# The last two layers of a four-layer graph network: dense float32 weights exchanged for two 8-bit masks by the sign of s+d

### What is the reference?

```python
Wh = h @ W
s, d = Wh @ a[:F, 0], Wh @ a[F:, 0]
e = leaky_relu(s[:, None] + d[None, :], slope)   # 0.2, 0.2, 0.01
attention = softmax(where(adj > 0, e, very_negative), axis=1)
x = layernorm(x + elu(attention @ Wh))
```

### What does the change do?

In `al` 1 and 2 no float32 block is made. With c the layer's shift, exp(leaky_relu(s+d)) is exp(s+d) where s+d is positive and exp(slope*(s+d)) where it is negative; both are products of a factor of i and a factor of j. ScalarE takes the sign of s[i]+d[j] as signed bytes (1 or 255), 128x1024 at a time; VectorE ands these bytes with the adjacency, whose ones are the byte 0x38 (1.0 as an 8-bit float), in 32-bit words: the mask of the negative edges. The exclusive-or of this mask with the adjacency is the mask of the positive ones, also on VectorE. The values times each of the two factors of j are cut into three bfloat16 pieces (3 x 65 = 195 columns), and TensorE multiplies 128x128 bytes of a mask, as the stationary side, with the 195 columns. The sums come out with rows i on the partitions; VectorE adds the three pieces (`pair_dve`), applies the factor of i to one of the two sums and adds them (`rows_dve`). s is spread along the free axis by TensorE's transpose of a broadcast column (`spread_pe`). The adjacency's way back from layer 1 moves from ScalarE to VectorE, on 32-bit words (`show_dve`). The layer norm's addition of epsilon moves from GpSimd to VectorE, and its four subtract-and-multiply operations become one subtraction and one product. Each engine's order of work in the last two layers is written out by hand, as the beginnings of two of them below show.

```diff
+    ONES8 = 0x38383838
+    MINUS8 = 0xB8B8B8B8 - 2 ** 32
+    PIECES = 3
+    HIGHEST = 1.1420073898156842e26
+    UNITS = NT
+    PAIRS = NT // 2
...
+        adj_words = adj[:, :, :, :].bitcast(I32)
+
+        def masks_in(region, dt):
+            flat = prob[:, region].rearrange("p t i -> p (t i)").bitcast(dt)
+            return flat.rearrange("p (g t i) -> p g t i", g=NG, t=NT)
+
+        def room(region, first, words):
+            return prob[:, region].rearrange("p t i -> p (t i)")[:, first:first + words]
+
+        signs = masks_in(1, I8)
+        mask = [masks_in(1, F8), masks_in(2, F8)]
+        mask_words = [masks_in(1, I32), masks_in(2, I32)]
+        PW = 2 * PIECES * FV
+        pieces = room(0, 0, NT * PW).bitcast(BF16).rearrange("p (l t m k f) -> p l t m k f", l=2, t=NT, m=2, k=PIECES)
+        scaled = room(0, NT * PW, 2 * GT * 2 * FV).rearrange("p (b t m f) -> p b t m f", b=2, t=GT, m=2)
+        sums = room(3, 0, 2 * GT * 2 * FV).rearrange("p (b t m f) -> p b t m f", b=2, t=GT, m=2)
...
+        def pair_sums(n):
+            first = (2, 4, 0)[n % 3]
+            return psum[:, first:first + 2, :].rearrange("p t (m c) -> p t m c", m=2)[:, :, :, 0:PIECES * FV]
+
+        def unit(words, u):
+            half, jp = divmod(u, UNITS // 2)
+            return words[:, 2 * half:2 * half + 2, 2 * jp:2 * jp + 2, :]
...
+        def norm_pool(pool, layer, g):
+
+            i = norm_at(layer, g)
+            pool.wait_ge(v_ready, i - NG + 1)
+            pool.tensor_tensor(rstd[:, i % 2, 0, :], v[:, i % 2, 0, :], powers[:, 0, :], ALU.pow).then_inc(rstd_ready, 1)
+
+        def last_piece(engine, al, g):
+
+            k = (al - 1) * NG + g
+            engine.wait_ge(piece1_ready, k + 1)
+            engine.tensor_tensor(pieces[:, al - 1, tiles(g), :, 2, :], scaled[:, g % 2],
+                                 pieces[:, al - 1, tiles(g), :, 1, :], ALU.subtract).then_inc(val_ready, 1)
...
-            with pool.Fori(0, 3 * NG // 2) as two:
-                for b in range(2):
-                    pool.wait_ge(mv_ready, two * 2 + (NG + b + 1))
-                    pool.tensor_tensor(v[:, b, 0, :], mv[:, b, :, 1], powers[:, 2, :], ALU.add).then_inc(v_ready, 1)
-                    pool.wait_ge(v_ready, two * 2 + (b + 1))
-                    pool.tensor_tensor(rstd[:, b, 0, :], v[:, b, 0, :], powers[:, 0, :], ALU.pow).then_inc(rstd_ready, 1)
+            norm_pool(pool, 1, 0)
+            norm_pool(pool, 1, 1)
+            last_piece(pool, 1, 0)
...
+        def scales_act(act, al, g):
+
+            k = (al - 1) * NG + g
+            act.wait_ge(shift_ready, 3 + 4 * (NL - 1))
+            act.wait_ge(sd_ready, k + 1)
+            if k > 1:
+                act.wait_ge(val_ready, NG + k - 1)
+            else:
+                act.wait_ge(va_done, 3 * NG + 1)
+            d = sd[:, al - 1, tiles(g), 1]
+            act.activation(scaled[:, g % 2, :, 0, F], d, ACT.Exp, bias=shift[:, al, 3:4], scale=slopes[al])
+            act.activation(scaled[:, g % 2, :, 1, F], d, ACT.Exp, bias=shift[:, al, 4:5],
+                           scale=1.0).then_inc(weight_ready, 1)
+            act.activation(c0[:, al - 1, tiles(g)], sd[:, al - 1, tiles(g), 0], ACT.Exp, bias=shift[:, al, 2:3],
+                           scale=slopes[al] - 1.0).then_inc(c0_ready, 1)
...
+        def signs_act(act, al, first, end):
+
+            for u in range(first, end):
+                half, jp = divmod(u, UNITS // 2)
+                gs = slice(2 * half, 2 * half + 2)
+                act.wait_ge(row_ready, (al - 1) * NG + 2 * half + 2)
+                if al == 1:
+                    act.wait_ge(va_done, 3 * NG + 2)
+                else:
+                    act.wait_ge(pair_done, PAIRS // 2 * (half + 1))
+                for jt in (2 * jp, 2 * jp + 1):
+                    act.wait_ge(sd_ready, (al - 1) * NG + jt // GT + 1)
+                    act.activation(signs[:, gs, jt, :], r_row[:, gs, :], ACT.Sign,
+                                   bias=sd[:, al - 1, jt, 1:2]).then_inc(signs_ready, 1)
...
-        def show_act(act, g):
-
-            for c in range(4):
-                t = slice(4 * c, 4 * c + 4)
-                act.activation(adj[:, g, t, :], hidden[:, g, t, :], ACT.Copy, bias=1.0).then_inc(adj_back, 1)
...
+        def show_dve(dve, g):
+
+            for c in range(4):
+                words = adj_words[:, g, 4 * c:4 * c + 4, :]
+                dve.tensor_scalar(words, words, MINUS8, ONES8, ALU.bitwise_xor, ALU.bitwise_and)
+
+        def sd_dve(dve, al, g):
+
+            dve.wait_ge(wh_done, al * NG + g + 1)
+            dve.tensor_copy(sd[:, al - 1, tiles(g), :], wh(MISC)[:, :, F:F + 2]).then_inc(sd_ready, 1)
+
+        def values_in_pieces(dve, al, g):
+
+            k = (al - 1) * NG + g
+            w = scaled[:, g % 2]
+            dve.wait_ge(weight_ready, al * NG + g + 1)
+            dve.tensor_tensor(w[:, :, :, 0:F], wh(MISC)[:, :, 0:F].unsqueeze(2).to_broadcast([PART, GT, 2, F]),
+                              w[:, :, :, F:FV].to_broadcast([PART, GT, 2, F]), ALU.mult).then_inc(scaled_ready, 1)
+            dve.wait_ge(scaled_ready, k + 1)
+            dve.tensor_copy(pieces[:, al - 1, tiles(g), :, 0, :], w).then_inc(piece0_ready, 1)
+            dve.wait_ge(piece0_ready, k + 1)
+            dve.tensor_tensor(w, w, pieces[:, al - 1, tiles(g), :, 0, :], ALU.subtract).then_inc(rest1_ready, 1)
+            dve.wait_ge(rest1_ready, k + 1)
+            dve.tensor_copy(pieces[:, al - 1, tiles(g), :, 1, :], w).then_inc(piece1_ready, 1)
+            if g == NG - 1:
+                last_piece(dve, al, g)
...
+        def masks_dve(dve, al, first, end):
+
+            for u in range(first, end):
+                dve.wait_ge(signs_ready, 2 * ((al - 1) * UNITS + u + 1))
+                dve.tensor_tensor(unit(mask_words[0], u), unit(mask_words[0], u), unit(adj_words, u),
+                                  ALU.bitwise_and).then_inc(mask0_ready, 1)
+                dve.wait_ge(mask0_ready, (al - 1) * UNITS + u + 1)
+                if al == 1:
+                    dve.wait_ge(va_done, 3 * NG + 3)
+                dve.tensor_tensor(unit(mask_words[1], u), unit(mask_words[0], u), unit(adj_words, u),
+                                  ALU.bitwise_xor).then_inc(mask1_ready, 1)
+
+        def pair_dve(dve, al, p):
+
+            n = (al - 1) * PAIRS + p
+            to = sums[:, p // 2 % 2, 2 * (p % 2):2 * (p % 2) + 2].rearrange("p t m f -> p (t m) f")
+            dve.wait_ge(pair_done, n + 1)
+            parts = pair_sums(n).rearrange("p t m c -> p (t m) c").rearrange("p a (k f) -> p a f k", k=PIECES)
+            dve.tensor_reduce(to, parts, AX_X, ALU.add).then_inc(pair_read, 1)
+
+        def rows_dve(dve, al, g):
+
+            k = (al - 1) * NG + g
+            b = (NG + k) % 2
+            low, high = sums[:, g % 2, :, 0, :], sums[:, g % 2, :, 1, :]
+            dve.wait_ge(pair_read, 2 * (k + 1))
+            dve.wait_ge(c0_ready, k + 1)
+            dve.scalar_tensor_tensor(out=low, in0=c0[:, al - 1, tiles(g)].unsqueeze(2).to_broadcast([PART, GT, FV]),
+                                     scalar=HIGHEST, in1=low, op0=ALU.min, op1=ALU.mult).then_inc(raised_ready, 1)
+            dve.wait_ge(raised_ready, k + 1)
+            dve.tensor_tensor(high, low, high, ALU.add).then_inc(total_ready, 1)
+            dve.wait_ge(total_ready, k + 1)
+            dve.reciprocal(rinv[:, tiles(g)], high[:, :, F]).then_inc(rinv_ready, 1)
+            dve.wait_ge(rinv_ready, NG + k + 1)
+            dve.tensor_tensor(h[:, b], high[:, :, 0:F], rinv[:, tiles(g)].unsqueeze(2).to_broadcast([PART, GT, F]),
+                              ALU.mult).then_inc(h_ready, 1)
+
+        def residual_dve(dve, al, g):
+
+            k = al * NG + g
+            dve.wait_ge(h_ready, k + 1)
+            dve.scalar_tensor_tensor(out=y[:, tiles(g), :], in0=h[:, k % 2], scalar=0.0, in1=x[:, tiles(g), :],
+                                     op0=ALU.max, op1=ALU.add).then_inc(y0_ready, 1)
+            dve.wait_ge(e_ready, k + 1)
+            dve.wait_ge(y0_ready, k + 1)
+            dve.scalar_tensor_tensor(out=y[:, tiles(g), :], in0=e[:, k % 2], scalar=1.0, in1=y[:, tiles(g), :],
+                                     op0=ALU.min, op1=ALU.add).then_inc(y_ready, 1)
+            layer_norm_dve(dve, LAYER[al], g, 0)
+            layer_norm_dve(dve, LAYER[al], g, 1)
+
+        def layers_dve(dve):
+            values_in_pieces(dve, 1, 2)
+            masks_dve(dve, 1, 3, 5)
+            sd_dve(dve, 1, 3)
+            masks_dve(dve, 1, 5, 6)
+            values_in_pieces(dve, 1, 3)
+            masks_dve(dve, 1, 6, 8)
+
+            pair_dve(dve, 1, 0)
+            pair_dve(dve, 1, 1)
+            rows_dve(dve, 1, 0)
+            masks_dve(dve, 1, 8, 9)
...
+        def spread_pe(pe, al, g):
+
+            k = (al - 1) * NG + g
+            pe.wait_ge(sd_ready, k + 1)
+            for q in range(GT):
```

(228 more changed lines are left out.)

141 lines of the change are left out of this document (73 added, 68 removed).

### Where does the old version spend its time?

How to read it: one execution, slowest core, us unless ns; L and a number is a source line. 1 busy time by engine, 2 the same in 40 slices (tenths; PEclk the granted TensorE clock), 3 DMA queues, 4 the chain that set the end, 5 groups by cost and what they waited for, 6 DMA issues and landing times.

```text
span 420.6 us, 7514 instructions
## 1 busy us (share of the span) xinstructions
PE 399.3 (95%) x3043; PEld 231.8 (55%) x3043; DVE 295.0 (70%) x705; ACT 189.6 (45%) x219; POOL 66.1 (16%) x104
## 2 busy tenths in 40 slices
PE   8999999999988999989999999999999999899991
PEld 6723343344335677769999999883343333333330
DVE  2297899947799999982231314665988796699993
ACT  3092745878978988899920001221203213211001
POOL 8000266753000000000000001111011010110111
PEclk9659999999999999999999999999999999999997
DMA  8999100000000000000000000000000000000000
GB/s 126 107 108 107 13 0 2 2 0 2 0 1 2 2 2 2 2 2 2 3 2 3 2 3 2 2 2 0 0 2 0 0 2 0 0 1 12 14 4 21
DMA packets 3137, 5.82 MB, mean 14 GB/s; under 512 B 352, under 2 KB 928, under 8 KB 3104
## 3 DMA queue, kind: packets, MB, share of 16 engines
q0 software_dynamic: 2304, 4.20, 10.0%
q1 hardware_dynamic: 800, 1.15, 0.8%
HBM read 17.41 MB, written 0.52 MB: 43 GB/s over the span
## 4 chain that ended last, share of the span: by engine, by line
issue 72%; PE 21%; POOL 4%; ACT 1%; DVE 1%; POOLq 0%; DVEq 0%
PE psum L987 14%; POOL rstd L337 2%; PE psum L944 2%; POOL v L335 2%; PE psum L933 1%; PE psum L923 1%; ACT prob L422 1%; PE psum L1175 1%; PE psum L952 1%; DVE x L644 0%; POOL h_scaled L278 0%; PE psum L971 0%; PE psum L1183 0%; PE psum L1020 0%; DVE w_src L885 0%
## 5 line engine op out<-in xcount | busy, mean ns | idle before, releaser
L987 PE MATMUL psum<-prob,val 128*65 128x512 f32 x384 | 172.5, 601 | 0.4 <-DVE prob L589 0.4
L589 DVE SCALAR_TENSOR_TENSOR prob<-r_row,b_col,adj 128x512 f32<-128x512 f32 x192 | 135.0, 748 | 0.0
L987 PEld LDWEIGHTS psum<-prob,val 128*65 128x65 f32 x384 | 51.4, 139 | 105.4 <-issue 78.0
L1155 PEld LDWEIGHTS psum<-val,prob 128*128 128x128 f16 x1536 | 86.3, 97 | 3.5 <-issue 2.3
L1155 PE MATMUL psum<-val,prob 128*128 128x128 f16 x1536 | 87.2, 218 | 1.0 <-DVE e L728 1.0
L343 ACT ACTIVATE xT<-psum 64x512 f32<-64x512 f32 x16 | 9.1, 589 | 103.5 <-PE psum L923 103.5
L335 POOL TENSOR_TENSOR v<-mv,powers 128x4 f32<-128x4 f32 x12 | 6.5, 546 | 294.6 <-DVE mv L626 294.6
L1166 PE MATMUL psum<-adj,hide 128*128 128x512 fp8e4 x128 | 48.6, 379 | 3.7 <-ACT r_row L427 1.1
L1167 PE MATMUL psum<-r_row 72*128 72x512 bf16 (+1 forms) x128 | 48.6, 380 | 0.0
L730 DVE TENSOR_REDUCE e<-psum 128x256 f32<-128x512 f32 x12 | 8.3, 691 | 47.2 <-PE psum L1155 47.2
L1092 PEld LDWEIGHTS psum<-val,prob 128*128 128x128 f16 x512 | 30.9, 97 | 8.4 <-DVE prob L841 2.0
(11 more groups left out here) (119 smaller groups left out, 349.1 us busy)
## 6 DMA issues: line engine op xcount, KB each, us to landing
adj<-adj_t POOLq DMA_DIRECT2D x16, 256.0 KB, 20.4
x<-x_rows SPq DMA_DIRECT2D x1, 512.0 KB, 3.5
out_rows<-x SPq DMA_DIRECT2D x4, 128.0 KB, 1.7
wts<-weights SPq DMA_DIRECT2D x1, 101.5 KB, 4.7
```

The costliest lines, as they stand in the source:

```text
L589: dve.scalar_tensor_tensor(out=prob[:, g, jt, :], in0=r_row[:, g, :], scalar=b_col[:, al % 2, jt:jt + 1], in1=adj[:, g, jt, :], op0=ALU.ma ...
L987: last = pe.matmul(psum[0:FV, k % 2, :], val[:, SLOT[al], jt, :], prob[:, g, jt, :], start=(jt == 0), stop=(jt == NT - 1))
L1155: last = pe.matmul(product_sums(k, q), prob16[:, g, jt, a, q * PART:(q + 1) * PART], val16[:, (n + 1) % 2, jt, 0:HALF], start=(q == 0 and ...
```

### How long did it take before?

| what | value |
|---|---|
| median of 3 runs | 424.25 us (424.09 to 424.81) |
| the profiled execution's own time | 422.5 us |
| its span | 420.6 us |
| mean granted TensorE clock | 0.974 of full |
| TensorE busy | 399.3 us, 95% |
| VectorE busy | 295.0 us, 70% |
| ScalarE busy | 189.6 us, 45% |
| GpSimd busy | 66.1 us, 16% |

### Did it help?

New time over old: 1.0575, so slower.

| | before | after |
|---|---|---|
| median | 424.17 us (4 runs, 422.92 to 424.81) | 447.15 us (4 runs, 446.91 to 449.37) |
| ratio | | 1.0575, 95% interval 1.0526 to 1.0623: slower |
| profiled execution, its span | 422.5 us, 420.6 us | 449.37 us, 447.6 us |
| mean granted clock | 0.974 | 0.921 |
| TensorE busy | 399.3 us | 388.4 us |

The ratio takes in two further executions of the changed kernel, of 448.74 and 450.95 us. The profile is of the slowest of the four runs.

The account below looks back on a forecast made before the run. VectorE was to become the limit of the last two layers: 101 us before TensorE's end plus 7 us of stalls, 108 us against 128.5 us, saves 20 us; 424.25 less 20 gives 404 us, between 391 and 417 us.

Parts of the forecast that it names:

- TensorE's new price: Last two layers: 1,024 products of 195 columns with 8-bit stationary bytes, at 87 ns each.
- the sum of 89 us: Last two layers: all 1,024 new TensorE products together, 89 us in place of 115 us, alone saving 26 us.
- VectorE's work: Last two layers: masks, pieces, reductions and the rest sum to 114 us on VectorE, 101 us before TensorE's end.
- A mask operation: Last two layers: 64 VectorE operations of 512 words at 0.69 us each, 44 us.
- ScalarE's signs: Last two layers: 64 sign operations on ScalarE at about 1.03 us, 66 us, which fit.
- To 101 us I add 7 us of stalls: Last two layers: waits for the last group's normalisation through GpSimd, ScalarE and TensorE add 7 us, giving 108 us.
- The other side named in the prediction: Last two layers: VectorE's fixed order stretches 101 us by 30 us or more, TensorE loses clock: 428 us; slower 0.08.
- The tail: After TensorE's last product: the remaining work stays near 8.7 us.

### Why was the prediction wrong?

The forecast was 404 us, 391 to 417, from 424.25; the kernel took 447.15 us.

**The main cause.** The last two layers grew by 29.5 us because TensorE stands idle for 39.9 us in them in place of 2.6 us. What costs the time is the order in which ScalarE and VectorE do their work: signs and reductions that could have run stood behind other operations, many of them still waiting for TensorE, and TensorE waited for them. With signs moved ahead on ScalarE and three reductions ahead on VectorE, all operations kept (and one wait added), the kernel took 418.5 us, 28.6 us less; ScalarE's order alone was worth 13.8 us, VectorE's alone 8.7 us. With both, the two layers took 127.7 us in place of 158.0: TensorE's idle time fell by 16.8 us and its busy time, at clock 0.96 in place of 0.85, by 13.5 us. Of the 43 us between forecast and measurement the orders so account for 28.6; the other 14.5 us stay open.

**TensorE's new price was right at full clock.** I forecast 87 ns for a product of 195 columns with 8-bit stationary bytes. 48 in a row took 88 ns each. But the sum of 89 us came out as 107.5 us, since the granted clock was 0.59 to 0.94 in the stage's 20 us windows; 24 products took 2.20 us at clock 1.00, and 3.85 to 4.10 us, at 0.50 to 0.56, behind waits of 3.5 to 3.8 us. The Trainium skill (TensorE: Matmul & The Clock Gate, section HAM oscillation) describes this shape in a kernel that waits for transfers: short groups of products with waits between them, where each wait makes the next group start slow. The trace agrees, with waits for other engines in place of transfers: in the kernel before, with TensorE busy 19 of 20 us, the clock was 1.00; here it fell to 0.59 between 380 and 400 us, and rose to 0.82 there when extra products filled a part of the waits. That left the time at 447.3 us.

**VectorE's work was right.** I forecast 101 us of it before TensorE's end; the trace has 100.8 us between TensorE's first and last product of the two layers. A mask operation was to take 0.69 us and took 0.68 or 0.69 us in the median. ScalarE's signs were to take 66 us and took 68.2 us.

**The step that failed: "To 101 us I add 7 us of stalls".** I took the busiest engine's work for the length of the stage, with one wait of a few microseconds per layer for the last group's norm. VectorE was idle for 57 us of the 158 us (158.0 less 100.8), not for 7. Cutting its mask work by about 22 us took only 9.4 us off the time (13.6 us off the two layers), and cutting ScalarE's signs by 47.5 us took off 11.0 us: neither engine's capacity was the limit. What I had missed is that the units of masks are handed round a ring (TensorE's turning, ScalarE's copy and signs, VectorE's masks, TensorE's products) with each engine's work in one fixed order, and ten times TensorE found no mask in store. This could be read from the orders written out in the changed kernel: in the last layer ScalarE's signs of unit 4 stand behind the copy of a row that TensorE makes only after its products of unit 3.

**The other side named in the prediction was the one that came.** It had VectorE's order stretching its 101 us by 30 us or more, to 428 us, with a lower clock, and slower had a chance of 0.08. The mechanism was of that kind, but ScalarE's order, which the prediction didn't name, was the larger part (13.8 us alone, against 8.7 us for VectorE's). The size was off too: 158.0 us stand where 101 us plus 30 us stood.

**The tail** was forecast at 8.7 us and is 10.1 us: a pair's reduction, the factor of i, the sum and the norm follow TensorE's last product. The reduction begins only 1.4 us after that product, as VectorE's order has the end of the norm of the group before ahead of it, which waits for GpSimd.

**What stays open:** 23.1 us of TensorE's idle time are left with both orders mended. By the waits, 10.6 us of them are for masks, 8.8 us for reductions and 2.4 us for GpSimd's part of the values; the longest, 4.8 us, is where the last layer needs the last group's rows of the layer before. Whether a longer lead for that group would bring the two layers to VectorE's 101 us of work wasn't tried, nor was the lower clock's own price separated from the waits.

### What carries over to other kernels?

A stage handed round several engines is as long as its busiest engine only if each has work in store. Before summing busy times, follow one unit of work through all queues, and in each queue look at what stands in front of it: an operation with ready inputs behind one that waits for TensorE can be lost time, and here it cost TensorE's clock as well. If a replacement lowers the work of the bound engine and the time rises, look first at the idle time of all engines together and at the order of the queues; here the order was worth more (28.6 us) than the change had cost (23 us).

### What did the runs show of the hardware?

- 8-bit stationary bytes with bfloat16 moving columns ran at 88 ns for 195 columns at full clock, in line with 57 ns for 128 columns of float16, and their weight loads were no shorter: 98 ns in the median, against 97 ns for float16 and 98 ns in the mean for bfloat16. The Trainium skill (TensorE: Matmul & The Clock Gate, section Weight-path perf modes) says that 8-bit floats without the double-row mode run at bfloat16's speed; the trace agrees.
- A mask operation of VectorE, 0.68 or 0.69 us in the median, took 1.51 and 1.62 us where it started during GpSimd's subtraction for the third piece of the values (L367), which took 1.13 to 1.14 us alone and 1.51 us here:

```profile
286.88 0.68 DVE L1043 TENSOR_TENSOR prob<-prob,adj 128x512 int32<-128x512 int32 x1
287.04 1.51 POOL L367 TENSOR_TENSOR prob<-prob 128x520 bf16<-128x520 f32 x1 [3.14 <-DVE prob L1035]
...
287.59 1.51 DVE L1048 TENSOR_TENSOR prob<-prob,adj 128x512 int32<-128x512 int32 x1
```

  The Trainium skill (GPSIMD Engine Reference, section 1, Specifications) says that the two engines share their interfaces to SBUF and collide when VectorE's instruction has two inputs there, as this one has. The trace agrees for the operation that started second: it ended 0.55 us after GpSimd's (289.10 and 288.55 us), and so it was the other time (277.79 and 277.25 us), while the one already running took its usual 0.68 us. It happened twice in the profiled run and cost VectorE under 2 us.
